# First attention with V as the stationary operand in four column groups, and its row sums spread by a shuffle

**Profiler page.** How to read it: one execution, slowest core, us unless ns; L and a number is a source line. 1 busy time by engine, 2 the same in 40 slices (tenths; PEclk the granted TensorE clock), 3 DMA queues, 4 the chain that set the end, 5 groups by cost and what they waited for, 6 DMA issues and landing times.

```text
span 311.6 us, 7663 instructions
## 1 busy us (share of the span) xinstructions
PE 273.1 (88%) x2555; PEld 227.6 (73%) x2555; DVE 190.4 (61%) x566; ACT 152.9 (49%) x374; POOL 152.1 (49%) x203
## 2 busy tenths in 40 slices
PE   5257649999999999999999888998999999999974
PEld 5146537787777777787777777756999888888863
DVE  8576655778777876778764743116776364454440
ACT  1022334567665765657656554303778744345410
POOL 5767889987668666786666610002333312111000
PEclk9759968999999999999999999999999999999997
DMA  6910010010000000000000004310000000110010
GB/s 195 262 23 25 1 27 0 15 29 25 2 13 16 13 13 0 13 13 13 13 1 15 15 13 116 90 39 2 0 3 0 2 1 2 38 41 26 25 50 26
DMA packets 9042, 9.46 MB, mean 30 GB/s; under 512 B 2867, under 2 KB 8311, under 8 KB 8760
## 3 DMA queue, kind: packets, MB, share of 16 engines
q1 hardware_dynamic: 7528, 7.24, 8.0%
q0 software_dynamic: 768, 1.57, 1.9%
q10 hardware_dynamic: 720, 0.31, 0.4%
HBM read 5.97 MB, written 3.15 MB: 29 GB/s over the span
## 4 chain that ended last, share of the span: by engine, by line
PE 66%; DVE 9%; POOL 8%; ACT 7%; DMA 4%; issue 4%; ACTq 1%; DVEq 0%; POOLq 0%; SPq 0%
PE psD L1231 11%; PE psC L1174 6%; PE psB L1191 5%; PE psT L1391 4%; POOL rno L476 4%; PE psT L1217 3%; PE psT L1374 3%; PE psA L1247 3%; PE psS L1354 3%; PE psS L1200 3%; PE psD L1181 3%; DMA lscale<-in_logit_scale 3%; PE psT L1326 2%; DVE xt_lo L877 2%; PE psB L1354 2%
## 5 line engine op out<-in xcount | busy, mean ns | idle before, releaser
L476 POOL TENSOR_TENSOR rno<-ssc,minus_half 128x24 f32<-128x24 f32 x16 | 67.2, 4200 | 5.0 <-DVE ssc L885 5.0
L1231 PE MATMUL psD<-vaug,et 128*128 128x51 f32 x384 | 51.0, 276 | 0.0
L1231 PEld LDWEIGHTS psD<-vaug,et 128*128 128x128 f32 x384 | 46.4, 191 | 3.4
L902 DVE TENSOR_REDUCE nmx<-psS 128x4 f16<-128x512 f32 x48 | 33.1, 689 | 23.7 <-PE psS L1200 23.6
L610 ACT ACTIVATE qkt<-psB 128x512 f16<-128x512 f16 x48 | 28.6, 596 | 16.7 <-PE psB L1191 16.7
L620 ACT ACTIVATE et<-psT 128x512 f32<-128x512 f32 x48 | 28.7, 598 | 4.9 <-PE psT L1218 4.1
L1191 PE MATMUL psB<-ident_h,qks 128*128 128x128 f16 x192 | 19.7, 227 | 3.6 <-POOL qks L487 3.6
L470 POOL TENSOR_TENSOR ve<-mv,eps 128x1 f32<-128x1 f32 x32 | 6.2, 194 | 30.4 <-DVE mv L865 26.6
L472 POOL TENSOR_TENSOR rs<-ve,minus_half 128x1 f32<-128x1 f32 x32 | 18.3, 571 | 2.5
L1140 PE MATMUL psT<-keep_in,ident_h 128*128 128x128 f16 x172 | 15.6, 266 | 3.5 <-DVE ident_b L746 3.5
L428 POOL DMA_INDIRECT word<-in_word_emb,ids_w x16 | 16.1, 1007 | 5.2 <-issue 3.8
(11 more groups left out here) (225 smaller groups left out, 699.8 us busy)
## 6 DMA issues: line engine op xcount, KB each, us to landing
h_scratch<-h1t SPq DMA_DIRECT2D x16, 96.0 KB, 1.6
out<-qkf SPq DMA_DIRECT2D x8, 192.0 KB, 2.0
word<-h_scratch SPq DMA_DIRECT2D x1, 1344.0 KB, 7.9
pos_row_i<-in_pos_ids SPq DMA_DIRECT2D x1, 1024.0 KB
wi_f<-in_w_in SPq DMA_DIRECT2D x1, 288.0 KB
word<-in_word_emb,ids_w POOLq DMA_INDIRECT x16, 4.1
type_tab<-in_type_emb SPq DMA_DIRECT2D x1, 192.0 KB
w_f<-in_w_qk SPq DMA_DIRECT2D x1, 192.0 KB
```

Source lines behind the costliest of these rows:

```text
L476: pool.tensor_tensor(rno[b][:], ssc[b][:], minus_half[:], ALU.pow).then_inc(s_rn, 1)
L902: dve.tensor_reduce(dst, psS[:, :, 0:2 * P].rearrange("q p (j c) -> q p j c", j=2), AX.X, ALU.max, negate=True).then_inc(s_mx, 1)
L1231: m = pe.matmul(pvw[:, h:h + WIDE, :], et[b][:, 2 * g + j, p, :], vaug[b][:, h:h + WIDE, :], start=True, stop=True)
```

**Timings so far.**

| | before |
|---|---|
| time, median of 3 | 312.33 us (311.92 to 313.45) |
| span of the profiled execution | 311.6 us |
| TensorE matmul (PE) busy | 273.1 us, 88% |
| VectorE (DVE) busy | 190.4 us, 61% |
| ScalarE (ACT) busy | 152.9 us, 49% |
| GpSimd (POOL) busy | 152.1 us, 49% |
| DVE busy from 105 to 120 us | 11.20 of 15.00 us |
| granted TensorE clock from 60 to 225 us | 1.00 of full speed |

**Task.**

```python
def _L0_attn_ref(x, in_proj_weight, in_proj_bias, logit_scale, head_scale, out_w, out_b):
    ...
    L, N, C = x.shape
    D = C // H
    qkv = x @ in_proj_weight.T + in_proj_bias
    q, k, v = jnp.split(qkv, 3, axis=-1)
    ...
    attn = jnp.einsum('nhld,nhmd->nhlm', _normalize(q), _normalize(k))
    ls = jnp.exp(jnp.minimum(logit_scale, LOGIT_SCALE_MAX))
    attn = attn * ls[None]
    attn = jax.nn.softmax(attn, axis=-1)
    o = jnp.einsum('nhlm,nhmd->nhld', attn, v)
    o = o * head_scale[None]
    o = o.transpose(2, 0, 1, 3).reshape(L, N, C)
    return o @ out_w.T + out_b
...
h = h + _L0_attn_ref(_layernorm(h, axis=-1), ...)
```

**Patch.** V with its ones column goes into slots of 32 columns, one for each head, and becomes the stationary operand; the exponentials become the moving one, 128 columns for each head. The four heads of a group write to four different groups of 32 columns of the array, and so to 32 partitions each of the result, which is now transposed: a head's 16 channels lie on 16 partitions and its row sum on the 17th. A shuffle on VectorE copies that partition to all 32 of its slot, for all 384 columns; a reciprocal and a multiply over 128 x 384 elements follow. The transposes on TensorE and their copy on ScalarE go, and the projection contracts over three chunks instead of two, with its weights laid out in the slots. The product that makes V goes to another PSUM bank (psA), and its copy moves to another place in the order of ScalarE.

```diff
@@ -140,11 +141,12 @@
         nmx = two("nmx", [P, P], F16)
         nmt = two("nmt", [P, P], F16)
         vnew = two("vnew", [P, C])
-        vaug = two("vaug", [P, H + WIDE - 1, DA])
+        vaug = two("vaug", [P, H, SLOT])
         et = two("et", [P, J, 2, P])
-        rsum = two("rsum", [P, H])
-        oa = two("oa", [P, 2 * P])
-        ot = two("ot", [P, 2, P])
+        rsum = two("rsum", [P, NG * P])
+        pv_seen = sb("pv_seen", [P, 1])
+        rinv = two("rinv", [P, NG * P])
+        ot = two("ot", [P, NG, P])
         h1t = two("h1t", [P, C])
 
         psA = pb("psA", [P, 512])
...
@@ -338,8 +339,7 @@
 
         trb = psB[:, 256:512].bitcast(F16)
         mtb = psB[:, 0:64].bitcast(F16)
-        pvw = psD[:, 256:256 + (H + WIDE - 1) * DA].rearrange("p (h d) -> p h d", d=DA)
-        pvo = pvw[:, 0:H, :]
+        pvt = psD[:, 0:NG * P]
 
 
         @block.sync
...
@@ -353,12 +353,12 @@
             sp.dma_start(wi_f[0:CB, 1, :], w_in[P:C, :]).then_inc(s_win, 16)
             sp.dma_start(wi_f[CB:CB + 1, 1, :], b_in.unsqueeze(0)).then_inc(s_win, 16)
             sp.wait_ge(s_zero, 3)
-            sp.dma_start(wo_f[:, 0, :], w_out[0:P, :]).then_inc(s_wop, 16)
-            sp.dma_start(wo_f[0:CB, 1, :], w_out[P:C, :]).then_inc(s_wop, 16)
-            sp.dma_start(wo_f[CB:CB + 1, 1, :], b_out.unsqueeze(0)).then_inc(s_wop, 16)
-            hs16 = head_scale.rearrange("h a b -> h (a b)")
-            sp.dma_start(hs_col[:, 0:1], hs16[0:P // D, :].unsqueeze(1).broadcast_to([P // D, D, 1])).then_inc(s_wop, 16)
-            sp.dma_start(hs_col[0:CB, 1:2], hs16[P // D:H, :].unsqueeze(1).broadcast_to([H - P // D, D, 1])).then_inc(s_wop, 16)
+            wo_by_slot = w_out.rearrange("(g j d) c -> j d g c", g=NG, d=D)
+            for j in range(HG):
+                rows = slice(SLOT * j, SLOT * j + D)
+                sp.dma_start(wo_f[rows, :, :], wo_by_slot[j]).then_inc(s_wop, 16)
+                sp.dma_start(hs_col[rows, :], head_scale[j, :].partition_broadcast(D)).then_inc(s_wop, 16)
+            sp.dma_start(wo_f[D:DA, 0, :], b_out.unsqueeze(0)).then_inc(s_wop, 16)
             sp.dma_start(wp_f[:, 0, :], w_p[0:P, :]).then_inc(s_wop, 16)
             sp.dma_start(wp_f[0:CB, 1, :], w_p[P:C, :]).then_inc(s_wop, 16)
             sp.dma_start(wp_f[CB:CB + 1, 1, :], b_p.unsqueeze(0)).then_inc(s_wop, 16)
...
@@ -583,10 +583,12 @@
                 wait(act, s_unit, t - 1)
                 act.activation(qkf[b][:], psC[:, 0:2 * C], ACT.Copy).then_inc(s_qc, 1)
 
-            def squares(t, b):
+            def copy_v(t, b):
                 wait(act, s_qkv, t + 1)
                 wait(act, s_va, t - 1)
-                act.activation(vnew[b][:], psD[:, 0:C], ACT.Copy).then_inc(s_v, 1)
+                act.activation(vnew[b][:], psA[:, 0:C], ACT.Copy).then_inc(s_v, 1)
+
+            def squares(t, b):
                 wait(act, s_qc, t + 1)
                 wait(act, s_ss, 2 * (t - 1) - 1)
                 act.activation(sq[b][:], qkf[b][:], ACT.Square).then_inc(s_sq, 1)
...
@@ -620,11 +622,6 @@
                 act.activation(et[b][:, 2 * g:2 * g + 2, :, :].rearrange("q j p c -> q p j c"),
                                psT[:, :, 0:2 * P].rearrange("q p (j c) -> q p j c", j=2),
                                ACT.Exp, scale=1.0 / KEY_SCALE).then_inc(s_ex, 1)
-
-            def copy_ot(t, b):
-                wait(act, s_oT, t + 1)
-                wait(act, s_pr, t - 1)
-                act.activation(ot[b][:].rearrange("p a n -> p (a n)"), psA[:, 2 * P:4 * P], ACT.Copy).then_inc(s_ot, 1)
 
             def stages(s, b, on):
                 for g in range(NG):
...
@@ -640,10 +637,9 @@
                         unit_hi(s - 3, 1 - b, g - 1)
                 if on(1):
                     copy_qk(s - 1, 1 - b)
+                    copy_v(s - 1, 1 - b)
                 if on(4):
                     copy_max(s - 4, b)
-                if on(5):
-                    copy_ot(s - 5, 1 - b)
                 if isinstance(s, int) and s == LAST:
                     late_setup()
 
...
@@ -806,8 +801,8 @@
 
             def late_setup():
 
-                dve.wait_ge(s_wop, 16 * 8)
-                for c in range(2):
+                dve.wait_ge(s_wop, 16 * 12)
+                for c in range(NG):
                     dve.tensor_scalar(wo_s[:, c, :], wo_f[:, c, :], hs_col[:, c:c + 1], None, ALU.mult).then_inc(s_ws, 1)
 
             def w2_setup():
...
@@ -893,7 +888,7 @@
             def augment_v(t, b):
                 wait(dve, s_v, t + 1)
                 wait(dve, s_pv, 3 * (t - 1))
-                dve.tensor_copy(vaug[b][:, 0:H, 0:D], vnew[b][:].rearrange("p (h d) -> p h d", d=D)).then_inc(s_va, 1)
+                dve.tensor_copy(vaug[b][:, :, 0:D], vnew[b][:].rearrange("p (h d) -> p h d", d=D)).then_inc(s_va, 1)
 
             def maxima(t, b, g):
                 wait(dve, s_sc, 3 * t + g + 1)
...
@@ -904,11 +899,13 @@
 
             def attn_out(t, b):
                 wait(dve, s_pv, 3 * t + 3)
-                dve.reciprocal(rsum[b][:].unsqueeze(2), pvo[:, :, D:DA]).then_inc(s_rc, 1)
+                dve.memset(pv_seen[:], 0.0)
+                dve.stream_shuffle(rsum[b][:], pvt, [D] * SLOT).then_inc(s_rb, 1)
+                wait(dve, s_rb, t + 1)
+                dve.reciprocal(rinv[b][:], rsum[b][:]).then_inc(s_rc, 1)
                 wait(dve, s_rc, t + 1)
-                wait(dve, s_oT, t - 1)
-                dve.tensor_tensor(oa[b][:, 0:C].rearrange("p (h d) -> p h d", d=D), pvo[:, :, 0:D],
-                                  rsum[b][:].unsqueeze(2).broadcast_to([P, H, D]), ALU.mult).then_inc(s_oa, 1)
+                wait(dve, s_pr, t - 1)
+                dve.tensor_tensor(ot[b][:].rearrange("p g n -> p (g n)"), pvt, rinv[b][:], ALU.mult).then_inc(s_oa, 1)
 
             def residual(t, b):
                 wait(dve, s_pr, t + 1)
...
@@ -1147,6 +1144,7 @@
             def pos_rows(t, b):
                 wait(pe, s_oh, t + 1)
                 wait(pe, s_h1, t - 5)
+                wait(pe, s_v, t - 1)
                 for k in range(3):
                     m = pe.matmul(psA[:, 0:C], onehot[b][:], pos_parts[:, k, :], start=(k == 0), stop=(k == 2))
                 m.then_inc(s_pos, 1)
...
@@ -1176,9 +1174,8 @@
 
             def v_product(t, b):
                 wait(pe, s_v, t)
-                wait(pe, s_oa, t - 3)
                 for x, w, first, last in qkv_parts(b):
-                    m = pe.matmul(psD[:, 0:C], x, w[:, 2 * C:3 * C], start=first, stop=last)
+                    m = pe.matmul(psA[:, 0:C], x, w[:, 2 * C:3 * C], start=first, stop=last)
                 m.then_inc(s_qkv, 1)
 
             def transposes(t, b, g):
...
@@ -1221,30 +1218,22 @@
             def weighted(t, b, g):
                 wait(pe, s_ex, 3 * t + g + 1)
                 if g == 0:
-                    wait(pe, s_v, t + 4 if not isinstance(t, int) else min(t + 4, T))
+                    wait(pe, s_oa, t)
                     wait(pe, s_va, t + 1)
                 for j in range(2):
                     for p in range(2):
-                        h = 4 * g + 2 * j + p
-
-
-                        m = pe.matmul(pvw[:, h:h + WIDE, :], et[b][:, 2 * g + j, p, :], vaug[b][:, h:h + WIDE, :], start=True, stop=True)
+                        i = 2 * j + p
+                        m = pe.matmul(pvt[SLOT * i:SLOT * (i + 1), g * P:(g + 1) * P], vaug[b][:, HG * g + i, :],
+                                      et[b][:, 2 * g + j, p, :], start=True, stop=True)
                 m.then_inc(s_pv, 1)
 
-            def out_transpose(t, b):
+            def project(t, b):
                 wait(pe, s_oa, t + 1)
-                wait(pe, s_lo, t + 5 if not isinstance(t, int) else min(t + 5, T))
-                wait(pe, s_h1, t)
-                for c in range(2):
-                    m = pe.transpose(psA[:, (c + 2) * P:(c + 3) * P], oa[b][:, c * P:(c + 1) * P], ident[:])
-                m.then_inc(s_oT, 1)
-
-            def project(t, b):
-                wait(pe, s_ot, t + 1)
+                wait(pe, s_v, t + 5 if not isinstance(t, int) else min(t + 5, T))
                 if isinstance(t, int) and t == 0:
-                    pe.wait_ge(s_ws, 2)
-                for c in range(2):
-                    m = pe.matmul(psA[:, 0:C], ot[b][:, c, :], wo_s[:, c, :], start=(c == 0), stop=(c == 1))
+                    pe.wait_ge(s_ws, NG)
+                for c in range(NG):
+                    m = pe.matmul(psA[:, 0:C], ot[b][:, c, :], wo_s[:, c, :], start=(c == 0), stop=(c == NG - 1))
                 m.then_inc(s_pr, 1)
 
             def stages(s, b, on):
...
@@ -1292,8 +1281,6 @@
                     keep_warm(psC, WARM_END[s])
                 if isinstance(s, int) and s > T:
                     keep_warm(psC, 6)
-                if on(5):
-                    out_transpose(s - 5, 1 - b)
 
             steps(pe, stages, T, LAST)
 
```

More of the change, by code:

```diff
@@ L53, in block_kernel @@
     DA = D + 1
-    WIDE = 3
+    SLOT = 32
+    HG = H // NG
```

(22 more changed lines are left out.)

**After the run.** Change in run time: +14.8%.

The changed kernel took 359.5 us in the median of four executions (357.85 to 365.99), the kernel before 312.47 us. The ratio is 1.148, with a 95% interval from 1.143 to 1.153: slower, and beyond the range of the prediction.

What follows compares the result with a forecast made beforehand. VectorE was to become the bound: 7.34 + 0.42 (xt_lo) + 0.56 (shuffle) + 2.5 (reciprocal) + 0.56 (multiply) + about 0.2 gives 11.6 us against 9.82; sixteen tiles at some 1.8 us add about 28 us. Predicted 339 us, range 327 to 350.

Steps and rivals of the forecast that it cites:

- TensorE's gain is hidden behind it: First attention: TensorE's saving from the shorter product with V stays hidden behind VectorE's new loop, 11.6 us against 9.82.
- The 0.2 us allowed for small things: In VectorE's new loop: about 0.2 us for the small memset and the waits between the instructions.
- TensorE looks like the bound: Steady first attention: chain of waits runs mostly through TensorE, product with V about 3.1 us of each stage.
- way to end faster: Reciprocal at one element per cycle costs 0.56 us; VectorE's loop about 9.6 us, time near 308 us; chance of faster 0.05.

**Why the prediction was wrong.**

The changed kernel took 359.5 us where 312.5 had been measured before, a ratio of 1.148; the forecast was 339 us with a range of 327 to 350. It was a sum over one pipeline stage: VectorE's instructions, with three new ones over 384 columns, were to take 11.6 us a stage where a stage had taken 9.8, and sixteen such stages were to cost about 28 us. (Added to 312 that gives 340; the forecast said 339.)

**The main cause was named, and its size was right.** The forecast read the cost of a reciprocal over 384 columns from two short ones (233 ns for 12 elements per row, 196 ns for 6, so 6.2 ns for each further element) and got 2.5 us; it takes 2.55 us. With that reciprocal replaced by a copy, and everything else of the change kept, the kernel took 313.6 us, the same as the kernel before (ratio 1.000, 0.997 to 1.004). So the reciprocal is what makes the change slow, all of it, by its own time and by what it does to TensorE.

**The step that failed is "TensorE's gain is hidden behind it".** It took for granted that TensorE, now the engine with time to spare, would keep its pace. Behind the reciprocal TensorE is idle for 1.93 us in each stage, and at the end of that wait its granted clock falls from 2.4 to 1.2 GHz, for about 6.8 us of a stage of 13.5 us. At half clock the projection takes 2.23 us instead of 1.19, and VectorE, which was to be the only bound, waits for TensorE three more times, 1.6 us in all. The forecast stage was 11.6 us; measured were 13.5 us in seven stages of the profiled execution and mostly 12.0 to 12.6 us in the others. When 30 extra matmuls were put into that wait, the clock stayed at full speed in nearly all stages, the stage fell to 11.82 us and the kernel to 344.4 us. So of the 47 us of loss some 31 to 32 us are VectorE's work and 15 to 16 us TensorE's clock; the forecast had 28 us of the first and nothing of the second. Without the clock's part the time would have been in the range.

**The same holds without the change.** The kernel before with one such reciprocal added on VectorE, and nothing else, took 405.2 us, its clock at 0.50 through most of the first attention; with 28 extra matmuls a stage in TensorE's idle time it took 338.6 us at full clock. One instruction of 2.55 us in each stage cost 27 us by itself and 63 to 67 us through the clock. That the changed kernel, with the same reciprocal and a shuffle besides, is faster than 405 us fits its shorter product with V, which leaves less TensorE work to run at half clock, and its clock, which comes back in each stage. What makes it come back was not taken apart.

**A small term was missing.** The loop was summed as if VectorE's wait for ScalarE's half of the split input (xt_hi) would vanish. It stayed at 0.44 us, behind transposes on TensorE, which themselves wait for VectorE. The 0.2 us allowed for small things was hardly needed, so the net is the 0.2 us between 11.6 and 11.82 us. Sixteen stages of 2.0 us more would give the 32 us, but not all stages grew so much: with the 30 extra matmuls holding the clock up, the fifteen intervals between the sixteen stages' starts were 26.7 us longer in sum than in the kernel before, 1.8 us each, and the rest lies ahead of the first and behind the last.

**"TensorE looks like the bound" was wrong as well, though it did no harm to the sum.** TensorE was busy 88% of the span, and the chain of waits ran mostly through it. But with shuffle and reciprocal left out of the changed kernel it took 311.5 us against 312.2 (ratio 0.991, 0.987 to 0.995), with the product with V down from 1.02 to 0.35 us for four heads and TensorE busy for 8.07 us of a stage in place of 9.62 us. The stage stayed at 9.9 us. The rows fit a loop that goes through VectorE, ScalarE and TensorE and in which that product does not stand: from VectorE's third maximum to the end of the second one took 7.4 us with the change as without it. TensorE's 9.62 us only just fitted into the 9.82 us of a stage, which may be why the chain followed backwards gave it the share. The forecast's way to end faster, a stage of 9.6 us and 308 us if the reciprocal were cheap, was therefore too good too: with a copy in its place, shorter still at 0.36 us, a stage took 10.1 us.

The Trainium skill (TensorE: Matmul & The Clock Gate, "Measured speedup vs the span model") gives a speedup of 2.38 for three packed column groups. Here four heads in four groups took 0.35 us against 1.02 before, a factor of 2.9. The operands changed places as well (128 moving columns for a head in place of 51), so this is another comparison than the page's, and the trace agrees only in that the packing pays.

**What to carry to other kernels.**

A reciprocal on VectorE was paid by the elements of a row, 2.55 us for 384 columns where a multiply of them takes 0.56 us. So the layout decides its price: the kernel before had the 12 sums of a row side by side, 0.23 us, and the transposed result of the new product has them along 384 columns. Taking the reciprocal ahead of the shuffle would not obviously help, since the partitions that hold the sums have 384 columns there too; no run tried it. When a change makes another engine the bound, ask what TensorE's new idle stretches do to its clock, and take the durations of its work at half clock into the loop; some 30 extra matmuls in the right wait tell quickly what the clock costs. And before making the busiest engine faster, walk the loop from one instruction to its next instance: what is not in it gains little.

**What the runs showed of the hardware.**

The reciprocal is close to linear at the three sizes measured: 196 ns for 6 elements per row, 233 ns for 12, 2,553 ns for 384, so (2553 - 233) / 372 = 6.2 ns per element. The shuffle of 384 columns took 0.60 us, near the 0.56 us of other instructions of that size, and loading its mask 0.01 us.

The clock fell to 1.2 GHz behind an idle stretch of TensorE of 1.93 us in each stage of the changed kernel, and in the old kernel with the added reciprocal twice behind one of 1.6 us. With a copy in place of the reciprocal the longest waits of a stage were 0.87, 0.58 and 0.55 us, and the clock was at 1.00 from 60 to 150 us.

The length of one wait does not tell it all. With 20 extra matmuls in the wrong place the clock stayed at 1.00 through a stage behind a wait of 1.58 us and fell in the next, behind one of 1.57 us. And without any reciprocal it fell now and then where no wait was over 0.9 us: for some 3 us at 158 us with the copy in its place, and to a mean of 0.90 from 120 to 150 us with the shuffle left out too. Both kernels keep TensorE less busy than the kernel before, 8.07 us of a 9.93 us stage in the latter against 9.62 of 9.82; that this is the reason is not shown.

In the changed kernel it came back within each stage; in the old one with the reciprocal it stayed at 0.50, in stages in which TensorE was busy for 16.04 of 16.87 us. No run here says what the difference is.
